# Attention: one 1024-wide exponential for both heads of a step, four banks for transposed scores, three for plain scores

**Profiler page.** The page is one execution under the profiler, slowest core; times in us unless marked ns, Lnnn a source line. Parts: engine busy times, 40 slices in busy tenths (PEclk is TensorE's granted clock), DMA queues, the critical chain, the costliest instruction groups (busy, mean ns, idle before and its releaser), DMA issues.

```text
span 1939.3 us, 23895 instructions
## 1 busy us (share of the span) xinstructions
PE 1864.7 (96%) x8448; PEld 1324.0 (68%) x8448; DVE 1118.7 (58%) x1690; ACT 696.0 (36%) x1112; POOL 375.8 (19%) x355
## 2 busy tenths in 40 slices
PE   5995899999999999899999999999999999999997
PEld 4784455545454545347888888888888888888886
DVE  4510665656565656545767566756665666567643
ACT  2311455655565555402323222222322232223221
POOL 3303000111110110102222222222222222222221
PEclk9998799999999999999999999999999999999999
DMA  6565404404414310052110111011101110110002
GB/s 213 167 224 149 97 10 93 84 20 87 86 26 83 80 37 4 12 206 65 33 33 0 32 32 32 0 32 32 32 0 32 32 32 0 32 32 0 0 1 87
DMA packets 88856, 109.30 MB, mean 56 GB/s; under 512 B 44248, under 2 KB 60632, under 8 KB 85008
## 3 DMA queue, kind: packets, MB, share of 16 engines
q1 hardware_dynamic: 88784, 108.39, 20.8%
HBM read 75.09 MB, written 29.59 MB: 54 GB/s over the span
## 4 chain that ended last, share of the span: by engine, by line
PE 56%; DVE 0%; ACT 0%; POOLq 0%; issue 0%; POOL 0%
PE p_gate L50 6%; PE p_gate L49 6%; PE p_gate L48 6%; PE p_out L48 6%; PE p_out L50 6%; PE p_out L49 6%; PE p_up L50 6%; PE p_up L49 6%; PE p_up L48 6%; PE p_out L1140 1%; PE p_gate L1140 1%; PE p_up L1140 1%; DVE acc L1075 0%; POOLq L831 0%; DVE inter L1055 0%
## 5 line engine op out<-in xcount | busy, mean ns | idle before, releaser
L590 ACT ACTIVATE e_sb<-p_st 128x512 f32<-128x512 f32 (+3 forms) x640 | 295.5, 549 | 261.6 <-PE p_st L741 139.5
L639 DVE TENSOR_REDUCE max_part<-p_s 128x1 f32<-128x512 f32 x384 | 240.6, 683 | 74.5 <-PE p_s L716 74.0
L764 PE MATMUL p_o<-e_sb,v_stack 128*33 128x512 f32 (+5 forms) x1280 | 251.0, 535 | 0.0
L716 PE MATMUL p_s<-k_stack,q_stack 96*128 96x512 f32 (+3 forms) x640 | 225.1, 406 | 22.4 <-DMA k_stack<-qk_scratch 19.7
L999 POOL TENSOR_SCALAR poly<-poly 128x1024 f32<-128x1024 f32 x64 | 71.2, 1112 | 876.4 <-ACT poly L966 876.4
L741 PE MATMUL p_st<-q_stack,k_stack 128*128 128x512 f32 (+3 forms) x640 | 226.2, 401 | 10.9 <-ACT e_sb L590 7.4
L1055 DVE SCALAR_TENSOR_TENSOR inter<-inter,gate 128x1024 f32<-128x1024 f32 x64 | 78.4, 1225 | 255.2 <-ACT inter L971 254.5
L635 DVE CUSTOM_DVE_ANT_0 masked_scores<-p_s,score_mask 128x128 f32<-128x128 f32 (+3 forms) x256 | 119.1, 487 | 165.6 <-PE p_s L716 163.4
L48 PE MATMUL p_out<-i_hi,w_hi 128*128 128x512 f32 x512 | 200.0, 391 | 3.1 <-DVE acc L1075 3.1
L50 PE MATMUL p_out<-i_hi,w_lo 128*128 128x512 f32 x512 | 199.8, 390 | 0.0
L49 PE MATMUL p_out<-i_lo,w_hi 128*128 128x512 f32 x512 | 199.7, 390 | 0.0
(11 more groups left out here) (103 smaller groups left out, 2613.1 us busy)
## 6 DMA issues: line engine op xcount, KB each, us to landing
q_stack<-qk_scratch SPq DMA_DIRECT2D x48, 256.0 KB, 7.3
k_stack<-qk_scratch SPq DMA_DIRECT2D x48, 256.0 KB, 8.5
qk_scratch<-out_hi SPq DMA_DIRECT2D x32, 256.0 KB, 2.6
qk_scratch<-out_lo SPq DMA_DIRECT2D x32, 256.0 KB, 3.2
scales<-in_gate_up_s SPq DMA_DIRECT2D x128, 64.0 KB, 2.3
x_sb<-in_x SPq DMA_DIRECT2D x4, 1024.0 KB, 12.8
xn_lo_scratch<-xn_lo_made SPq DMA_DIRECT2D x1, 4096.0 KB, 12.7
v_scratch<-out_v SPq DMA_DIRECT2D x16, 256.0 KB, 2.0
```

The lines of the kernel that those rows point to most:

```text
L590: nc.scalar.activation(e_sb[:, x % E_BUFS, :, 0:w], p_st[:, x % ST_BUFS, :, 0:w], ACT.Exp, scale=SCALE).then_inc(exp_done, 1)
L639: nc.vector.reduce_max(part, p_s[:, slot[n] % S_BUFS, 0:w], AX.X).then_inc(maxed, 1)
L716: nc.tensor.matmul(p_s[:, slot[n] % S_BUFS, 0:w], q_stack[p % PB][a][0:ROWS, i * P:(i + 1) * P], k_stack[p % PB][a][0:ROWS, b * W:b * W + ...
L764: last = nc.tensor.matmul(p_o[a * VW:a * VW + width, q0:], v_stack[p % PB][:, kt, a, 0:width], e_sb[:, x % E_BUFS, a if PH == 2 else 0, 0: ...
```

**Starting point.**

| what | before |
| --- | --- |
| median of 3 runs | 1939.92 us (1938.9 to 1941.08) |
| profiled execution, its own time | 1941.45 us |
| its span in the trace | 1939.3 us |
| TensorE matmul busy | 1864.7 us, 96% |
| VectorE busy | 1118.7 us, 58% |
| ScalarE busy | 696.0 us, 36% |
| exponentials (line 590) | 295.5 us in 640 |
| plain-score matmuls (line 716) | 225.1 us in 640 |
| transposed-score matmuls (line 741) | 226.2 us in 640 |
| row maxima of full units (line 639) | 240.6 us in 384 |

**Reference program.**

```python
q, k, v = (qkv[0], qkv[1], qkv[2])
scale = 1.0 / jnp.sqrt(jnp.float32(head_dim))
scores = jnp.einsum('bhqd,bhkd->bhqk', q, k) * scale
causal = jnp.tril(jnp.ones((S, S), dtype=bool))
scores = jnp.where(causal, scores, jnp.finfo(scores.dtype).min)
probs = jax.nn.softmax(scores, axis=-1)
attn = jnp.einsum('bhqk,bhkd->bhqd', probs, v)
attn = jnp.transpose(attn, (0, 2, 1, 3)).reshape(B, S, H)
...
x = x + _L0_attn_ref(xn, L0_attn_w_qkv, L0_attn_w_o) + _L0_ffn_ref(xn, ...)
```

**Change tried.** Transposed scores now come in two buffers of two banks, each for both heads of a step, in place of three buffers of one bank. One activation takes both heads of a step (1024 wide, less on the diagonal). p_s has three banks in place of four. e_sb keeps its size (8 times 1024 in place of 16 times 512). A step's first matmul waits for the exponential two steps before; the value products wait for one exponential a step. The copy of p_o goes behind the first step of a group, before it went behind the third half-step. TensorE's order of units between the scores is one pattern for all groups.

```diff
...
     ONE = D + 1
     GS = 4
     LEAD = 4
-    PH = 1
-    ST_BUFS = 3
-    E_BUFS = 16
-    S_BUFS = 4
+    ST_BUFS = 2
+    E_BUFS = 8
+    S_BUFS = 3
     UNITS_GROUP = 8
     UNITS_FIRST = (20, 12)
     UNITS_AHEAD = 56
...
     NS = len(STEPS)
     NSTEP = PAIRS * NS
     NG = NSTEP // GS
-    PIECES = 2 // PH
     CHUNK_END = {s: STEPS[s][0] for s in range(NS) if s + 1 == NS or STEPS[s + 1][0] != STEPS[s][0]}
     CHUNK_START = [next(s for s in range(NS) if STEPS[s][0] == qc) for qc in range(TC)]
     DIAG = [kt >= 4 * qc for qc, kt, _ in STEPS]
...
         q_stack = [[sb(f"q_stack{i}{a}", [P, S], F32R) for a in range(2)] for i in range(PB)]
         k_stack = [[sb(f"k_stack{i}{a}", [P, S], F32R) for a in range(2)] for i in range(PB)]
         v_stack = [sb(f"v_stack{i}", [P, TT, 2, VW], F32) for i in range(PB)]
-        e_sb = sb("e_sb", [P, E_BUFS, PH, W], F32)
+        e_sb = sb("e_sb", [P, E_BUFS, 2, W], F32)
         o_sb = sb("o_sb", [P, 2, W], F32)
         recip = sb("recip", [P, W], F32)
         rsum_rows = sb("rsum_rows", [P, S], F32)
...
         mask_k = sb("mask_k", [P, P], BF16)
         score_mask = sb("score_mask", [P, W], F32)
         masked_scores = sb("masked_scores", [P, 2, W], F32)
-        p_st = ctx.enter_context(nc.psum_tensor("p_st", [P, ST_BUFS, PH, W], F32))
+        p_st = ctx.enter_context(nc.psum_tensor("p_st", [P, ST_BUFS, 2, W], F32))
         p_s = ctx.enter_context(nc.psum_tensor("p_s", [P, S_BUFS, W], F32))
         p_o = ctx.enter_context(nc.psum_tensor("p_o", [P, W], F32))
 
...
                 nc.scalar.activation(q_stack[p % PB][a][ROWS:P, r * W:(r + 1) * W],
                                      p_s[ROWS:P, slot[p, r, a] % S_BUFS, :], ACT.Copy).then_inc(max_rows, 1)
 
-            def exps(x):
-                g, heads = piece(x)
+            def exps(g):
                 if g >= NSTEP:
                     return
                 w = W - STEPS[g % NS][2]
-                act.wait_ge(st_ready, x + 1)
-                if x >= E_BUFS:
-                    act.wait_ge(pv_done, piece(x - E_BUFS)[0] + 1)
-                nc.scalar.activation(e_sb[:, x % E_BUFS, :, 0:w], p_st[:, x % ST_BUFS, :, 0:w], ACT.Exp,
+                act.wait_ge(st_ready, g + 1)
+                if g >= E_BUFS:
+                    act.wait_ge(pv_done, g - E_BUFS + 1)
+                nc.scalar.activation(e_sb[:, g % E_BUFS, :, 0:w], p_st[:, g % ST_BUFS, :, 0:w], ACT.Exp,
                                      scale=SCALE).then_inc(exp_done, 1)
 
             def copy_out(p, qc):
...
 
             for t in TURNS[-1]:
                 max_row(*t)
-            for x in range(LEAD * PIECES):
-                exps(x)
+            for g in range(LEAD):
+                exps(g)
             for k in range(NG):
-                x = (GS * k + LEAD) * PIECES
-                for n in range(3):
-                    exps(x + n)
+                g = GS * k + LEAD
+                exps(g)
                 copy_out_before(k)
-                for n in range(3, GS * PIECES):
-                    exps(x + n)
+                for n in range(1, GS):
+                    exps(g + n)
                 for t in TURNS[k]:
                     max_row(*t)
 
...
                                             max_cols[:, a, 4 * r + t, :], ident[:, :], start=True, stop=True)
                 last.then_inc(max_turned, 1)
 
-            def scores_t(x):
-
-                g, (a,) = piece(x)
+            def scores_t(g):
+
                 if g >= NSTEP:
                     return
                 p, s = divmod(g, NS)
                 qc, kt, q0 = STEPS[s]
-                if kt == 0:
-                    pe.wait_ge(max_rows, turn_index[p, qc, a] + 1)
-                if x >= ST_BUFS:
-                    pe.wait_ge(exp_done, x - ST_BUFS + 1)
-                last = nc.tensor.matmul(p_st[:, x % ST_BUFS, 0, 0:W - q0], k_stack[p % PB][a][:, kt * P:(kt + 1) * P],
-                                        q_stack[p % PB][a][:, qc * W + q0:(qc + 1) * W], start=True,
-                                        stop=not DIAG[s])
-                if not DIAG[s]:
-                    last.then_inc(st_ready, 1)
-
-            def mask_t(x):
-
-                if piece(x)[0] < NSTEP:
-                    nc.tensor.matmul(p_st[:, x % ST_BUFS, 0, 0:P], ident[:, :], mask_k[:, :], start=False,
-                                     stop=True).then_inc(st_ready, 1)
+                if g >= ST_BUFS:
+                    pe.wait_ge(exp_done, g - ST_BUFS + 1)
+                for a in range(2):
+                    if kt == 0:
+                        pe.wait_ge(max_rows, turn_index[p, qc, a] + 1)
+                    last = nc.tensor.matmul(p_st[:, g % ST_BUFS, a, 0:W - q0], k_stack[p % PB][a][:, kt * P:(kt + 1) * P],
+                                            q_stack[p % PB][a][:, qc * W + q0:(qc + 1) * W], start=True,
+                                            stop=not DIAG[s])
+                if DIAG[s]:
+                    for a in range(2):
+                        last = nc.tensor.matmul(p_st[:, g % ST_BUFS, a, 0:P], ident[:, :], mask_k[:, :], start=False,
+                                                stop=True)
+                last.then_inc(st_ready, 1)
 
             def product_v(g):
                 p, s = divmod(g, NS)
...
                     pe.wait_ge(v_loaded[p % PB], 32 * (p // PB + 1))
                 if kt == 0 and p * TC + qc:
                     pe.wait_ge(o_copied, p * TC + qc)
-                pe.wait_ge(exp_done, (g + 1) * PIECES)
+                pe.wait_ge(exp_done, g + 1)
                 width = ONE if p < PAIRS - 1 else VW
                 for a in range(2):
-                    x = g * PIECES + (a if PH == 1 else 0)
                     last = nc.tensor.matmul(p_o[a * VW:a * VW + width, q0:], v_stack[p % PB][:, kt, a, 0:width],
-                                            e_sb[:, x % E_BUFS, a if PH == 2 else 0, 0:W - q0], start=kt == 0,
+                                            e_sb[:, g % E_BUFS, a, 0:W - q0], start=kt == 0,
                                             stop=s in CHUNK_END)
                 last.then_inc(pv_done, 1)
 
...
             for t in TURNS[-1]:
                 turn_max(*t)
             pe.wait_ge(filled, NF)
-            for x in range(0, LEAD * PIECES, 2):
-                scores_t(x)
-                scores_t(x + 1)
-                mask_t(x)
-                mask_t(x + 1)
+            for g in range(LEAD):
+                scores_t(g)
             pe.wait_ge(o_cleared, 1)
             for k in range(NG):
-                x = (GS * k + LEAD) * PIECES
+                g = GS * k + LEAD
                 units = units_of(k)
 
                 def some_units(part, parts):
                     for n in units[part * len(units) // parts:(part + 1) * len(units) // parts]:
                         scores(n)
 
-                if DIAG[(GS * k + LEAD) % NS]:
-                    for n in (0, 2, 4, 6):
-                        scores_t(x + n)
-                        scores_t(x + n + 1)
-                        mask_t(x + n)
-                        mask_t(x + n + 1)
-                        for part in {0: (0, 1, 2), 2: (3,), 4: (4, 5), 6: (6,)}[n]:
-                            some_units(part, 8)
-                else:
-                    for n in range(GS * PIECES):
-                        scores_t(x + n)
-                        for part in {2: (0, 1), 3: (2,), 4: (3,), 5: (4, 5), 6: (6,)}.get(n, ()):
-                            some_units(part, 8)
+                for n, parts in enumerate(((0, 1), (2, 3), (4, 5), (6,))):
+                    scores_t(g + n)
+                    for part in parts:
+                        some_units(part, 8)
                 for t in TURNS[k]:
                     turn_max(*t)
                 for g in range(GS * k, GS * k + GS):
```

More of the change, by code:

```diff
@@ L369, in attention @@
     slot = {what: n for n, what in enumerate(ring)}
-    def piece(x):
-        return x // PIECES, range(2) if PH == 2 else (x % 2,)
     with ExitStack() as ctx:
@@ L491, in _ @@
                 if 0 < p < PAIRS - 1:
-                    sp.wait_ge(st_ready, p * NS * PIECES)
+                    sp.wait_ge(st_ready, p * NS)
                     load_pair(sp, p + 1)
```

**Estimate beforehand.** TensorE was taken to bound the attention, with ScalarE pacing full-width score blocks. Full-width groups about 0 and diagonal groups +3 to +9 us were summed as 1940 + 4 = 1944 us, range 1926 to 1960.

**Outcome.** Run time went up by 0.84%.

| what | before | after |
| --- | --- | --- |
| median | 1940.5 us (1938.9 to 1942.5, 4 runs) | 1956.65 us (1956.05 to 1958.38, 4 runs) |
| ratio to before, 95% interval | | 1.0084 (1.0067 to 1.0102) |
| span in the trace | 1939.3 us | 1954.5 us |
| ScalarE busy | 696.0 us | 681.7 us |
| VectorE busy | 1118.7 us | 1118.6 us |

The kernel forecast at 1944 us took 1956.65 us. First the page of the changed kernel, from its costliest groups (out<-in, count | busy us, mean ns | idle before and what ended it).

What follows compares the result with a forecast made beforehand.

Steps and rivals of the forecast that it cites:

- ScalarE paces the score blocks of full width: Full-width score blocks: eight exponentials take 4.03 us and set the pace; the two-step buffer saves about 0.4 us each, up to 19 us.
- In the diagonal groups TensorE has no ScalarE pacing to lose: Diagonal groups, 8.53 us from one to the next: TensorE is not paced by ScalarE there, so no gain was counted.
- A pair of 512-wide exponentials as one saves 0.05 to 0.08 us a step: ScalarE: one 1024-wide activation, nearest measured 1029 ns, replaces a pair taking 1.01 us; perhaps 0.05 to 0.08 us saved a step.
- In full-width groups the lost bank gives that gain back: Full-width score blocks: three banks make the last unit wait for five maxima, not four; net about 0, -0.2 to +0.2 us each.
- In diagonal groups the turns wait one unit later: Diagonal groups: the two turns of the maxima wait one unit later, 0.2 us on each of 32, 6 us.
- The strongest way to the other side, 1926 us: Full-width groups: narrow VectorE units free three banks in time, the buffer hides ScalarE, 48 groups gain 0.3 us each; faster given 0.32.

**Why the prediction was right in direction and range, and short in size.**

The cause: the change takes one of the four banks of plain scores. A unit of plain scores and a turn of the maxima then each wait for a row maximum that VectorE makes one unit later, and it is worst at the turns, which stand in front of the value products. With the bank count set from four to three and nothing else, the kernel before took 1976.42 us, 36 us more. With the row maxima cut to half the columns in both kernels, so that VectorE holds nobody up, the changed kernel took 1914.24 us and the one before 1928.17: the loss is gone and a gain of 14 us is seen. With the turns moved behind two of the four value products, the changed kernel took 1940.65 us instead of 1956.65, and the kernel before 1942.99.

Group times below are counted from the first score matmul of one group's block to that of the next, as the mean of six pairs of heads in a trace; a pair has four groups on the diagonal and six of full width.

- *ScalarE paces the score blocks of full width, and the two-step buffer lets each shrink by about 0.4 us, up to 19 us over 48.* The waits were read rightly, the gain was put in the wrong place. Weight loads of transposed scores waited 62.4 us for exponentials before and 12.5 us after. But with short row maxima in both kernels the six full-width groups of a pair took 42.06 us in the one before and 42.04 in the changed one: no gain. The traces suggest why, though no run tests it: four wide exponentials in a row take about 3.79 us in place of 4.03 for eight narrow ones, but the first starts 1.00 us into the block instead of 0.77, as it needs the scores of both heads. Only beside a lost bank did full-width groups get shorter: with three banks in both, 44.11 us without the rest of the change and 42.81 with it.
- *In the diagonal groups TensorE has no ScalarE pacing to lose.* This step failed. With short maxima in both kernels the four diagonal groups of a pair took 32.66 us in the one before and 30.85 in the changed one, 0.45 us each: the whole gain of the change lies there. In a diagonal block of the kernel before, a weight load of transposed scores waits 0.44 us for an exponential (at 671.22 us); after the change the same block has no such wait. Whether the buffers or TensorE's new order of units take it away stays open.
- *A pair of 512-wide exponentials as one saves 0.05 to 0.08 us a step.* Nearly right, and minor. Three in a row take 2.87 us, so one follows another after (2.87 - 1.03) / 2 = 0.92 us, against 1.01 us for two of 512. Split in two again in the changed kernel they cost 4.7 us in all. The rest of the 14 to 20 us comes from the two-step buffer with half the waits, TensorE's new order and the earlier copy of p_o; these were not run one by one. The Trainium skill, ScalarE: Activation LUTs, section What ACT_TABLE_LOAD costs, gives 186 ns + 0.833 ns an element for an activation with immediate scale and bias, and 93 ns of overlap back to back, by which 1024 elements are estimated at 1039 ns alone and 946 ns in a row; the trace is near it with 1027 and about 920 ns.
- *In full-width groups the lost bank gives that gain back, sum about 0, at most 0.2 us either way.* The sum held, the two terms did not, and that is in part luck. The whole change cost 0.11 us a full-width group (42.13 to 42.81 us for six), 5.4 us over 48. The bank alone cost 0.33 us a group (42.13 to 44.11), and the rest of the change gained 0.22 beside three banks and nothing where VectorE was out of the way.
- *In diagonal groups the turns wait one unit later, 0.2 us on each of 32, 6 us.* The mechanism is right; this is the term of the sum that was sized too small. The four diagonal groups of a pair took 1.71 us more, 0.43 us each, 13.7 us over 32. For full-width groups the forecast had added up VectorE's maxima one by one; here it put a flat number. The same sum gives it: in one diagonal group of the trace after (its score block from 683.57 to 689.14), VectorE starts 0.54 us into the block, takes the masked maximum with its accumulator read, a reduction of 0.18 us and six full maxima, and is done 5.11 us into the block. The second turn waits for that sixth maximum, and the products start 0.46 us later, at 5.57 us. The same block before the change was 4.96 us long, with that one wait of 0.44 us in it. This is the worst of the pair's four, 0.60 us longer with its products; the others are 0.31 to 0.40 us longer. The Trainium skill, TensorE: Matmul & The Clock Gate, section Step-by-step: what each phase is for, says that TensorE pulls weight loads ahead but keeps matmuls in program order. The trace agrees: the products' exponentials had been done since the group before, yet the first product (689.14) came only after the second turn (688.82).
- *The strongest way to the other side, 1926 us: the narrow units keep three banks free in time, and 48 full-width groups gain 0.3 us each.* It did not come about with full maxima. Made short, they led to 1914.24 us, below even that, but through the diagonal groups.

The forecast of 1944 us has 4 us of loss in it, though its own terms, 0 and 6 us, add up to 1946; measured were 16.15 us. With 13.7 us for the diagonal groups and 5.4 for the others the sum would have been about 1959 us.

**What to carry to other kernels.**

Banks of PSUM are one budget: before a ring of one consumer is widened, walk the ring of the other through its worst block, slot by slot, with the consumer's own durations. Look above all at what stands in the queue directly ahead of work that is ready: here two turns that waited for a row maximum held back value products that waited for nothing. Often the order mends what the buffer count broke: moving them behind two products was worth 16 us in the kernel with three banks and nothing in the one with four. And a wait that is gone is not yet time gained: here the waits for exponentials fell by 50 us, and the blocks of full width grew no shorter.

**What was not expected.**

- One bank of eight was worth 36 us of 1940 (1976.42 against 1939.99), though VectorE is busy for only 58% of the span. In the attention stage it gets its units in a burst of 4 to 5 us and stands idle for the rest of the group (idle for 3.52 us ahead of one such burst before the change, 3.95 us after it), so that within a burst it is the slower of the two engines.
- Short row maxima took 12 us off the kernel before (1928.17 us), while a pair of heads in the steady part took 74.73 us against 74.90. Most of those 12 us lie at the start of attention: its first exponential came at 206.10 us instead of 208.19, and where two diagonal groups first follow each other, the exponentials of the first of them began at 276.33 us instead of 286.39. So 10 us were gained by then.
- Moving the turns made the kernel before 3 us slower (ratio 1.0016, 1.0007 to 1.0026). Its four diagonal groups of a pair took 33.14 us instead of 32.77, its full-width groups 42.15 instead of 42.13; 0.37 us over eight pairs is 3.0 us. In one of them the products, now in two parts around the turns, took 1.84 + 1.84 = 3.68 us instead of 3.56 in one.
